# Attention of a fused block: the mask added on TensorE, the scores read from PSUM

## The diff under test

The mask is no longer added by VectorE. In each step a product of the identity (128 x 128) with the mask, broadcast over the eight groups (128 x 512), opens the accumulation in the scores' bank, and the product of queries and keys is accumulated onto it. The maximum and the exponentials read the bank; the SBUF copy of the scores and its semaphore are gone. The wait for the earlier exponentials moves from VectorE to TensorE, ahead of the mask's product.

```diff
-        sm = [sb(f"sm{i}", [P, G, T]) for i in range(2)]
...
                 def scores(n, par):
                     v.wait_ge(s["as_mm"], n + 1)
-                    v.wait_ge(s["aexp_rdy"], n + 1)
-                    sb_ = bank[par][:, :].rearrange("p (g t) -> p g t", g=G)
-                    v.tensor_tensor(sm[par][:, :, :], sb_, amask[:, :].unsqueeze(1).broadcast_to([P, G, T]),
-                                    ALU.add).then_inc(s["smx_rdy"], 1)
-                    v.wait_ge(s["smx_rdy"], n + 1)
-                    v.tensor_reduce(amax[par][:, :], sm[par][:, :, :], AX.X, ALU.max, negate=True).then_inc(s["am_rdy"], 1)
+                    v.tensor_reduce(amax[par][:, :], bank[par][:, :].rearrange("p (g t) -> p g t", g=G), AX.X, ALU.max,
+                                    negate=True).then_inc(s["am_rdy"], 1)
...
                     for g_ in range(G):
-                        ins = c.activation(ap_[par][:, g_ * T:(g_ + 1) * T], sm[par][:, g_, :], ACT.Exp, bias=amax[par][:, g_:g_ + 1])
+                        ins = c.activation(ap_[par][:, g_ * T:(g_ + 1) * T], bank[par][:, g_ * T:(g_ + 1) * T], ACT.Exp, bias=amax[par][:, g_:g_ + 1])
...
                 def scores(n, par, bpar, b, rp):
                     t.wait_ge(s["qk_rdy"], b + 1)
-                    t.matmul(bank[par][:, :], qb[bpar][:, rp * P:(rp + 1) * P], kb[bpar][:, :, :], start=True,
+                    t.wait_ge(s["aexp_rdy"], n + 1)
+                    t.matmul(bank[par][:, :].rearrange("p (g t) -> p g t", g=G), ident,
+                             amask[:, :].unsqueeze(1).broadcast_to([P, G, T]), start=True, stop=False)
+                    t.matmul(bank[par][:, :], qb[bpar][:, rp * P:(rp + 1) * P], kb[bpar][:, :, :], start=False,
                              stop=True).then_inc(s["as_mm"], 1)
...
                 t.sem_inc(s["ao_mm"], 4)
+                t.wait_ge(s["l_in"], 16 * NL)
                 t.wait_ge(s["tr_used"], 3 * NT)
```

More of the change, by code:

```diff
@@ L304, in build @@
         yg_mm yg_rdy y_mm x1_rdy out_done st_rdy stat_rdy
-        qk_rdy v_rdy as_mm  smx_rdy am_rdy aexp_rdy at_mm aT_rdy ao_mm ao_used attb_mm att_x exp_in""".split()
+        qk_rdy v_rdy as_mm am_rdy aexp_rdy at_mm aT_rdy ao_mm ao_used attb_mm att_x exp_in""".split()
         names += "mx_xt_rdy mx_up_mm mx_up_rdy mx_down_rdy mx_th_rdy mx_z_rdy mx_zt_mm mx_zt_rdy".split()
```

## The program it belongs to

```python
xq = q.reshape(b, s, N_KV_HEADS, N_REP, HEAD_DIM)
xk = k.reshape(b, t, N_KV_HEADS, HEAD_DIM)
xv = v.reshape(b, t, N_KV_HEADS, HEAD_DIM)
scores = jnp.einsum('bsgrd,btgd->bgrst', xq, xk) / math.sqrt(HEAD_DIM)
scores = scores + mask
probs = jax.nn.softmax(scores.astype(jnp.float32), axis=-1).astype(q.dtype)
out = jnp.einsum('bgrst,btgd->bsgrd', probs, xv)
...
x = x + jnp.tanh(g_xattn[1]) * _L1_xattn_ref(_layernorm(x, axis=-1), ctx_1024, ctx_1024, 0, mask_SxS2_ff0)
```

## Where the time went without the edit

| what | value |
|---|---|
| time, median of 3 runs | 1309.04 us (1308.19 to 1310.52) |
| profiled execution, its own time | 1308.34 us |
| profiled execution, span | 1306.5 us |
| attention steps, first exponential to start of the last | 970.8 to 1070.0 us of the span |
| 968 to 1076 us: busy PE, VectorE, ScalarE, GpSimd | 75.9, 84.2, 79.7, 25.8 us of 108 |
| 968 to 1076 us: granted TensorE clock | 0.98 |

### Its profile

The page is one execution under the profiler, slowest core; times in us unless marked ns, Lnnn a source line. Parts: engine busy times, 40 slices in busy tenths (PEclk is TensorE's granted clock), DMA queues, the critical chain, the costliest instruction groups (busy, mean ns, idle before and its releaser), DMA issues.

```text
span 1306.5 us, 36488 instructions
## 1 busy us (share of the span) xinstructions
PE 1056.6 (81%) x14640; PEld 658.2 (50%) x14640; DVE 708.5 (54%) x2417; ACT 411.1 (31%) x1244; POOL 188.7 (14%) x361
## 2 busy tenths in 40 slices
PE   5777777777777777794199999999947767889998
PEld 3577777777777777752133333333423333335543
DVE  6655555555555555545544444443958885635535
ACT  2322222222222222211034444442147762115531
POOL 0000000000000000000011111112722310012222
PEclk8755555555555555557599999999979998889999
DMA  8000000000000000011464347353600004038744
GB/s 230 3 3 3 3 4 3 3 3 3 3 3 3 3 3 4 3 50 65 152 234 138 129 139 249 114 191 124 185 24 1 0 1 161 25 138 286 270 128 122
DMA packets 35700, 104.65 MB, mean 80 GB/s; under 512 B 6038, under 2 KB 6422, under 8 KB 32855
## 3 DMA queue, kind: packets, MB, share of 16 engines
q1 hardware_dynamic: 17366, 56.29, 12.9%
q0 software_dynamic: 8960, 29.37, 7.6%
q10 hardware_dynamic: 9216, 16.78, 3.4%
HBM read 79.32 MB, written 23.10 MB: 78 GB/s over the span
## 4 chain that ended last, share of the span: by engine, by line
PE 47%; DVE 22%; issue 16%; ACT 8%; DMA 4%; SPq 1%; POOL 1%; POOLq 0%; DVEq 0%; ACTq 0%
PE bank L1330 12%; PE bank L1194 10%; PE bank L1346 6%; PE bank L1215 4%; PE bank L1265 3%; ACT region L1079 2%; PE bank L1205 2%; PE bank L1318 2%; DMA work<-hid_d,tli 2%; DVE region L515 2%; PE bank L1171 2%; DVE xres L800 2%; ACT prob L992 2%; ACT tg L995 2%; DVE gsum L566 1%
## 5 line engine op out<-in xcount | busy, mean ns | idle before, releaser
L1330 PE MATMUL bank<-region,work 128*64 x512 | 197.2, 529 | 6.0 <-POOLq L905 6.0
L1333 PE MATMUL bank<-region,work 128*64 128x512 f32 (+1 forms) x512 | 197.0, 529 | 0.0
L771 DVE COPY region<-region 128x512 f32 (+1 forms) x256 | 94.9, 380 | 121.0 <-PE bank L1333 91.4
L1194 PE MATMUL bank<-va,region 128*16 128x2 f32 x4096 | 126.3, 167 | 20.8 <-ACT region L990 20.8
L1194 PEld LDWEIGHTS bank<-va,region 128*16 128x16 f32 x4096 | 119.3, 103 | 39.4 <-ACT region L990 37.9
L1171 PE MATMUL bank<-al,region 128*128 128x16 f16 x2080 | 115.9, 175 | 22.6 <-DVE al L562 18.9
L1171 PEld LDWEIGHTS bank<-al,region 128*128 128x128 f16 x2080 | 105.5, 104 | 31.8 <-DVE al L562 27.3
L909 POOL DMA_INDIRECT work<-hid_d,tli x64 | 60.9, 951 | 374.3 <-PE bank L1318 241.0
L1330 PEld LDWEIGHTS bank<-region,work 128*64 128x64 f32 x512 | 66.2, 139 | 95.8 <-issue 85.1
L1173 PE MATMUL bank<-al,region 128*128 128x16 f16 x2080 | 106.8, 174 | 0.0
L990 ACT ACTIVATE region<-region 128x112 f32<-128x112 f32 (+1 forms) x320 | 73.3, 282 | 96.4 <-DVE region L536 96.4
(11 more groups left out here) (240 smaller groups left out, 1697.4 us busy)
## 6 DMA issues: line engine op xcount, KB each, us to landing
region<-in_w SPq DMA_DIRECT2D x16, 1024.0 KB, 5.3
region<-in_w SPq DMA_DIRECT2D x32, 512.0 KB, 5.0
y_d<-work ACTq DMA_DIRECT2D x64, 256.0 KB, 2.5
hid_d<-hid SPq DMA_DIRECT2D x16, 256.0 KB, 3.8
region<-in_w SPq DMA_DIRECT2D x16, 256.0 KB, 5.7
region<-in_s SPq DMA_DIRECT2D x3, 1024.0 KB, 4.9
xres<-in_x SPq DMA_DIRECT2D x8, 256.0 KB, 4.0
region<-comb_d SPq DMA_DIRECT2D x2, 1024.0 KB, 10.0
```

The source lines that it names most:

```text
L771: v.tensor_copy(lane_up[m][:, c, :], wexp[m][0][:, bass.ds(at, 1), c, :].rearrange("p x n -> p (x n)")).then_inc(s["mx_up_rdy"], 1)
L1194: ins = t.matmul(EB[0:B, 2 * u:2 * u + 2], th[:, u * B:(u + 1) * B], va2[:, :], start=False, stop=(u == NU - 1))
L1330: t.matmul(bank[2 + b.par][0:mo.TG, 0:2 * I], xgT[b.par][:, c, 0:mo.TG], up[:, bass.ds(at, 1), c, :].rearrange("p x n -> p (x n)"), start= ...
L1333: t.matmul(bank[2 + b.par][mo.TG:P, 0:2 * I], xgT[b.par][:, c, mo.TG:P], lane_up[m][:, c, :], start=(c == 0), stop=(c == HC - 1)).then_inc ...
```

## Timing with the edit

Change in run time: -0.48%.

| what | before | after |
|---|---|---|
| median of 7 runs | 1310.52 us (1308.19 to 1312.12) | 1303.22 us (1300.36 to 1306.29) |
| ratio after / before | | 0.9952 (95% interval 0.9938 to 0.9965) |
| span of the profiled execution | 1306.5 us | 1301.2 us |
| first exponentials of step 0 to those of step 31 | 970.79 to 1068.27 us | 971.59 to 1061.52 us |
| the same for one step (divided by 31) | 3.14 us | 2.90 us |

A forecast was written before the change was run, and what follows sets the result against it. A two-step latency loop (about 6.4 us) bounds the kernel before; then TensorE, 1.16 + 1.13 + 0.95 - 0.07 + 0.1, about 3.27 us a step against 3.17, adds 3 us over 32 steps: 1312 us, between 1306 and 1318.

The forecast's parts named there:

- What bounds the kernel before: In the attention, a loop of latencies over two steps, exponentials to maximum, about 6.4 us, with no engine full.
- The loop after the change: Exponentials, transposes and values, mask and scores, maximum, handing over: 2.02 + 1.16 + 2.08 + 0.69 + some 0.1, 6.05 us.
- the handing over: Term of the attention's two-step loop after the change, put at some 0.1 us.
- TensorE's need of time: TensorE's work in a changed attention step, 1.16 + 1.13 + 0.95 us, less 0.07, plus 0.1: about 3.27 us, the new limit.
- The price of a pass: Time a second matmul pass adds on TensorE: 1.13 - 0.655 = 0.475 us, so the mask's product costs about 0.95 us.
- The 0.1 us for a further wait and the loop's branch: Estimated addition to TensorE's time in each attention step after the change, 0.1 us.
- ScalarE and VectorE have room, so what they save brings nothing: In an attention step ScalarE needs 2.6 us and VectorE 2.1 us, so savings there gain no time.
- The way named for the other side: Four TensorE passes closer than 0.475 us, transposes without gap: 3.06 us a step, about 1305.5 us; faster had chance 0.2.

## Review

### Why the prediction was wrong

**What bounds the kernel before: right.** The prediction said that no engine was full and that a loop over two steps (exponentials, transposes and values, scores, mask, maximum), about 6.4 us long, set the pace. With the exponentials alone made faster (eight in 1.75 instead of 2.02 us, by reading PSUM, the addition still on VectorE) a step fell from 3.15 to 3.04 us, the mean of the last 28 steps. The addition, now made in the bank, took 0.73 instead of 0.68 us; half of 0.27 - 0.05 us is 0.11 us, as a loop over two steps would have it.

**The loop after the change: right for what it counted.** The prediction put the loop without the addition, with exponentials at their old speed, at 6.05 us, 3.0 a step. With the mask on TensorE and exponentials that read SBUF, a step took 3.02 us. That it fits so well is in part luck: in one such loop of that kernel's trace, 6.01 us long, mask and scores took 1.98 us instead of the 2.08 us reckoned, and the handing over 0.19 us instead of 0.1.

**TensorE's need of time: the step that failed.** The prediction made it about 3.27 us a step and concluded that TensorE would become the limit, above the old 3.17 us, and that the kernel would be 3 us slower. TensorE did become the limit: making the mask's product twice added 0.85 us, all of its time, to every step. But TensorE needs 2.93 us, not 3.27. The 0.34 us fall apart so:
- The four passes of mask and scores were put at 2.08 us less 0.07 for overlap, 2.01 us; from the start of the mask to the next transposes they take 0.96 + 0.86 = 1.82 us. The price of a pass, 0.475 us, came from a lone pair, 1.13 us less the mean duration of a pass, 0.655 us, and that mean mixes a first pass of 0.70 us with a second of 0.59 us. A duration is not the distance at which passes follow one another: in a stream a pass of 592 ns lets its successor start after 0.43 us, so mask and scores end after 1.98 us, not 2.08, and the next transposes start 0.16 us before that end, not 0.07.
- The 0.1 us for a further wait and the loop's branch does not show at all. The added wait asks for exponentials that the transposes of the step before had already waited for, and the branch leaves no gap between steps.
- From the transposes to the next product it took 1.12 us, not 1.16.

The trace of the kernel before had the price of a streamed pass. The chain of waits in its second mixture shows this piece (start, duration, line, count), eight passes of the same 512 columns:

```profile
1267.88 3.44 PE bank L1265 x8
```

That is 0.43 us a pass, at a granted clock of 1.00. The Trainium skill says the same in general on the page "TensorE: Matmul & The Clock Gate", section "Step-by-step: what each phase is for": a lone matmul pays for its drain, while in a stream the drain overlaps the next one's fill and only the streamed columns count. The traces here agree that a stream is closer than the durations: 592 ns a pass, 0.43 us from one to the next. In the amount they differ: by that page's rule in the Trainium skill, N cycles for N columns, an estimate for 512 columns at 2.4 GHz is 0.21 us, and an f32 pass took twice that here.

**"ScalarE and VectorE have room, so what they save brings nothing": wrong for ScalarE.** With TensorE at 2.93 us, exponentials of 2.02 us would have held a step at 3.02 us; from PSUM they take 1.75 us, and the loop drops below TensorE's need. That is worth 2.54 us over the last 28 steps (84.61 us with exponentials from SBUF, 82.07 us with the whole change).

**The way named for the other side came true.** The prediction's strongest way to a faster kernel was that the passes stream closer than 0.475 us and the transposes follow without a gap, with 3.06 us a step and 1305.5 us. That happened, and went further: 2.93 us a step and 1303.22 us. The prediction had given a faster kernel a chance of 0.2 only.

**The main cause of the outcome.** Before, TensorE stood idle for 0.4 to 1.5 us in almost every one of the 32 steps, 29.4 us in all, while scores went through an addition and eight exponentials. The change shortened that loop at two places: the addition left VectorE (alone, with exponentials still from SBUF, 3.69 us less over the last 28 steps) and the exponentials read PSUM (alone, with the addition still on VectorE, 3.15 us less). Together they brought 6.23 us over these steps, 3.15 to 2.93 us each, and not more, because at 2.93 us a step TensorE is full. Two passes more a step are some 0.85 us of work for TensorE, but the mask's product lengthens a step by 0.29 us only, for without it a step takes 2.64 us. Another 1.31 us of the 7.55 us by which the way from the first step's exponentials to the last step's became shorter lie in the first three steps, where TensorE's granted clock was 0.50 for 3 us before and 1.00 after; whether the change did that stays open.

### What to carry to other kernels

Price work that moves onto a pipelined engine by the start-to-start distance in a full stream of the same shape, found anywhere in the trace, and not by the duration of a lone instruction or by the end of a lone pair. Where two limits come out within a few per cent of each other (here TensorE's 2.93 us against a loop of 3.02 us), price every speed-up in the loop as well, also on an engine that has idle time: its latency is in the loop even if its busy time is not the limit. Count as idle time to be filled what the trace shows ahead of the engine, here about 0.9 us a step, less what the change itself takes from it: here some 0.56 us were left to fill. And compare steps behind the first few, where the granted clock is the same in both traces.

### What the runs showed of the hardware

Eight exponentials of 128 x 64 took 1.75 us from PSUM and 2.02 us from SBUF, although a single one lasts nearly the same, 330 and 334 ns. The gain is in the overlap: from one start to the next it is (1.75 - 0.33) / 7 = 0.20 us from PSUM and (2.02 - 0.334) / 7 = 0.24 us from SBUF, so neighbours overlap by 0.13 and 0.09 us. The page "ScalarE: Activation LUTs" of the Trainium skill, section "What ACT_TABLE_LOAD costs", gives 0.093 us of overlap for back-to-back instructions: that agrees with the runs from SBUF, and from PSUM the measurement is larger. The copy out of PSUM that follows the exponentials took 0.64 us after exponentials from PSUM and 0.57 us after those from SBUF, in every kernel run here, but it gives nothing back, as it begins earlier against the exponentials: from the start of the eight to the end of the copy it is 2.22 us in the changed kernel (1011.72 to 1013.94 us) and 2.50 us in the kernel before (1011.46 to 1013.96 us), 0.28 us less.
